# Candidate digits of the expert choice in PSUM, and the last expert's down sums in two banks with one gating operation each

## What was changed

The four digits lie in a PSUM bank (bank 5, which nothing else uses during the choice) and no longer in SBUF. For the last expert, the down sums of the second half of its tokens go into bank 3 and those of the first half stay in bank 1. TensorE signals after each half. VectorE first puts bias times gate into the result tile, ahead of the sums, and then makes each half's result as sum times gate plus that, in one operation. GpSimd scatters each half when it is ready, where before it waited for both.

```diff
--- before.py
+++ after.py
@@ -2774,7 +2774,7 @@
         cnt, off, need = s.sb("cnt", [P, 2], F32R), s.sb("off", [P, 4]), s.sb("need", [P, 1])
         chosen = s.sb("chosen", [P, 1])
 
-        cnts, digit = s.sb("cnts", [P, 4], F32R), s.sb("digit", [P, 4], U32)
+        cnts, digit = s.sb("cnts", [P, 4], F32R), bank[5][:, 0:4].bitcast(U32)
         cur, cand, keep = s.sb("cur", [P, 1], U32), s.sb("cand", [P, 4], U32), s.sb("keep", [P, 4])
         posT = s.sb("posT", [P, E * T])
         slots = s.sb("slots", [P, P], BF16)
@@ -2799,6 +2799,10 @@
         yp = [s.sb(f"y_{n}", [P, 2, F, CAP], F32R) for n in ("hi", "lo")]
         tb, db = bank[0], bank[1]
         ub = [bank[4], bank[5], lb]
+
+        def down_sum(e, h):
+            return bank[3][:, 0:D] if e == E - 1 and h == 1 else db[:, h * D:(h + 1) * D]
+
         bl = s.sem("biases_loaded")
         gl = [s.sem(f"gathered{i}") for i in range(3)]
         (tturned, gts, ghs, gls, yhs, yls, ups, gelus, downs, biased, gated, scattered) = (s.sem(n) for n in (
@@ -2882,10 +2886,13 @@
                                             bass.IndirectOffsetOnAxis(ap=idx[:, e, h:h + 1], axis=0)).then_inc(gl[u], 16)
 
             def scatter(e):
-                pool.wait_ge(gated, (e + 1) * CT)
+                if e < E - 1:
+                    pool.wait_ge(gated, (e + 1) * CT)
                 if e >= 1:
                     pool.wait_ge(scattered, 16 * e * CT)
                 for h in range(CT):
+                    if e == E - 1:
+                        pool.wait_ge(gated, e * CT + h + 1)
                     pool.indirect_dma_start(out, bass.IndirectOffsetOnAxis(ap=idx[:, e, h:h + 1], axis=0),
                                             res[:, e % 2, h, :], None, compute_op=ALU.add).then_inc(scattered, 16)
 
@@ -2968,10 +2975,11 @@
                 for h in range(CT):
                     for j in range(F):
                         for p_, (a, b) in enumerate(PASSES):
-                            mm = pe.matmul(db[:, h * D:(h + 1) * D], yp[a][:, e % 2, j, h * P:(h + 1) * P],
+                            mm = pe.matmul(down_sum(e, h), yp[a][:, e % 2, j, h * P:(h + 1) * P],
                                            ew.w2T[b][:, e % 2, j * D:(j + 1) * D], start=j == 0 and p_ == 0,
                                            stop=j == F - 1 and p_ == 2)
-                mm.then_inc(downs, 1)
+                    if h == CT - 1 or e == E - 1:
+                        mm.then_inc(downs, 1)
 
             tokens(0)
             for e in range(E):
@@ -3050,7 +3058,7 @@
             dve.wait_ge(gturned, 1)
             step(dve.tensor_copy(G[:, :], bank[0][:, 0:P]))
             for k in range(STEPS):
-                step(dve.scalar_tensor_tensor(cand[:, :], digit[:, :], 2 * (STEPS - 1 - k), cur[:, 0:1].broadcast_to([P, 4]),
+                step(dve.scalar_tensor_tensor(cand[:, :], digit, 2 * (STEPS - 1 - k), cur[:, 0:1].broadcast_to([P, 4]),
                                               ALU.logical_shift_left, ALU.bitwise_or))
                 for j in range(1, 4):
                     ins = dve.tensor_scalar(hit[:, j - 1, :], G[:, :], cand[:, j:j + 1].bitcast(F32), 0.0, ALU.is_ge, ALU.add,
@@ -3161,7 +3169,14 @@
                     mark(e + AHEAD + 1)
                 if e >= 1:
                     gated_result(e - 1)
-            gated_result(E - 1)
+            u, last = (E - 1) % 2, E - 1
+            dve.wait_ge(scattered, 16 * CT * (last - 1))
+            for h in range(CT):
+                step(dve.tensor_scalar(res[:, u, h, :], b2[:, last, :], cgate[:, last, h:h + 1], None, ALU.mult))
+            for h in range(CT):
+                dve.wait_ge(downs, last + h + 1)
+                dve.scalar_tensor_tensor(res[:, u, h, :], down_sum(last, h), cgate[:, last, h:h + 1], res[:, u, h, :],
+                                         ALU.mult, ALU.add).then_inc(gated, 1)
 
 
 SHORT = {
```

## What the kernel has to compute

```python
tok = x.reshape(-1, d)                                # 2048 x 256
gate = jax.nn.softmax(tok @ Wgate.T, axis=-1)         # 2048 x 8
vals, idx = jax.lax.top_k(gate.T, k_cap)              # k_cap = 2048 / 8 = 256
...
g = _ln(tok[idx_flat], mlp_g, mlp_b).reshape(k_cap, E, d)
y = jnp.einsum('ked,ehd->keh', g, fc1s) + b1s         # up, 256 -> 1024
y = jax.nn.gelu(y, approximate=True)
y = jnp.einsum('keh,edh->ked', y, fc2s) + b2s         # down, 1024 -> 256
y = y * w[..., None]                                  # by the gate
tok = tok.at[idx_flat].add(y.reshape(-1, d))
```

## Baseline

| what | value |
|---|---|
| time, median of 3 runs | 1924.94 us (1920.02 to 1927.59) |
| span of the profiled execution | 1917.0 us |
| busy in the span | PE 92%, DVE 75%, ACT 60%, POOL 40% |
| `cand` operation, 15 of them, shortest / median / longest | 161 / 665 / 1171 ns |
| granted TensorE clock, 1742 to 1797 us / 1797 to 1817 / 1817 to 1900 | 0.50 / 0.76 / 1.00 |
| PE busy, 1840 to 1900 us | 59.02 of 60 us |
| last scatters (from 1885 us on): issue to landing, median | 3.8 us |
| first gather of tokens starts, after its indices | 1788.77 us |

### Profiler output for the unedited kernel

How to read it: one execution, slowest core, us unless ns; L and a number is a source line. 1 busy time by engine, 2 the same in 40 slices (tenths; PEclk the granted TensorE clock), 3 DMA queues, 4 the chain that set the end, 5 groups by cost and what they waited for, 6 DMA issues and landing times. The chain is left out here.

```text
span 1917.0 us, 37457 instructions
## 1 busy us (share of the span) xinstructions
PE 1760.7 (92%) x14461; PEld 1165.1 (61%) x14461; DVE 1443.5 (75%) x2470; ACT 1152.2 (60%) x2061; POOL 758.3 (40%) x674
## 2 busy tenths in 40 slices
PE   7998999898999999998989699999999999893697
PEld 5766589697533333346767455566666666492597
DVE  5666745754769999987887688788888888566795
ACT  3332333533158888876567577777777777533485
POOL 3465620364131402001565555554455445305143
PEclk9999999999759999999999899999999999996699
DMA  5001000201523211212669945455556655126363
GB/s 163 1 1 28 1 15 1 67 1 50 176 70 99 57 43 41 67 31 91 208 190 274 254 111 122 113 121 122 118 116 144 156 144 123 34 89 192 107 195 58
DMA packets 196193, 191.28 MB, mean 100 GB/s; under 512 B 64496, under 2 KB 154352, under 8 KB 195760
## 3 DMA queue, kind: packets, MB, share of 16 engines
q1 hardware_dynamic: 190768, 180.50, 35.2%
q0 software_dynamic: 3072, 4.20, 1.3%
q10 hardware_dynamic: 2176, 4.19, 0.6%
HBM read 121.20 MB, written 67.37 MB: 98 GB/s over the span
## 5 line engine op out<-in xcount | busy, mean ns | idle before, releaser
L1624 POOL TENSOR_SCALAR l3h_prob<-l3h_prob,l3h_inv 128x1024 f32<-128x1024 f32 x256 | 283.4, 1119 | 285.3 <-DVE l3h_inv L1584 285.3
L1824 DVE TENSOR_REDUCE l2h_nm<-l2h_rowb 128x1 f32<-128x1024 f32 x256 | 302.4, 1217 | 27.9 <-PE l2h_rowb L1756 27.4
L1577 DVE TENSOR_REDUCE l3h_nmax<-l3h_score 128x1 f32<-128x1024 f32 x256 | 309.3, 1213 | 12.7 <-PE l3h_score L1514 8.2
L1875 ACT ACTIVATE l2h_pT<-l2h_score 128x512 f32<-128x512 f32 x512 | 273.8, 597 | 56.4 <-PE l2h_score L1772 38.1
L1607 ACT ACTIVATE l3h_prob<-l3h_score,l3h_nmax 128x1024 f32<-128x1024 f32 x256 | 282.3, 1112 | 2.9 <-DVE l3h_nmax L1577 2.7
L1539 PE MATMUL l3h_out<-l3h_pT,l3h_vs 128*64 128x512 f32 x1024 | 247.3, 604 | 0.8 <-ACT l3h_osb L1600 0.8
L1569 DVE COPY l3h_pT<-l3h_ring 128x512 f32<-128x512 f32 x256 | 175.5, 686 | 96.3 <-PE l3h_ring L1527 96.3
L1571 ACT ACTIVATE l3h_pT<-l3h_ring 128x512 f32<-128x512 f32 x256 | 154.0, 602 | 140.0 <-PE l3h_ring L1527 140.0
L1527 PEld LDWEIGHTS l3h_ring<-ident,l3h_prob 64*128 64x128 f32 x4096 | 158.9, 138 | 127.1 <-POOL l3h_prob L1624 111.5
L1527 PE MATMUL l3h_ring<-ident,l3h_prob 64*128 64x64 f32 x4096 | 176.2, 225 | 9.7 <-POOL l3h_prob L1624 8.0
L1786 PE MATMUL l2h_out<-l2h_pT,l2h_vs 128*32 128x256 f32 (+1 forms) x1792 | 163.0, 438 | 0.0
(11 more groups left out here) (482 smaller groups left out, 4201.3 us busy)
## 6 DMA issues: line engine op xcount, KB each, us to landing
q3first<-l_q SPq DMA_DIRECT2D x64, 256.0 KB, 4.5
l3h_Q<-l_q SPq DMA_DIRECT2D x64, 256.0 KB, 4.4
l_q<-l3qkv_hi SPq DMA_DIRECT2D x16, 512.0 KB, 5.2
l_q<-l3qkv_lo SPq DMA_DIRECT2D x16, 512.0 KB, 4.6
l_k<-l3qkv_hi SPq DMA_DIRECT2D x16, 512.0 KB, 4.2
l_k<-l3qkv_lo SPq DMA_DIRECT2D x16, 512.0 KB, 3.4
k3first<-l_k SPq DMA_DIRECT2D x64, 128.0 KB, 4.5
l3h_vs<-l_v SPq DMA_DIRECT2D x32, 256.0 KB, 2.9
```

Source lines behind the costliest of these rows:

```text
L1577: dve.tensor_reduce(self.nmax[:, g % 4:g % 4 + 1], self.score[g % 2][:, :], AX.X, ALU.max, negate=True).then_inc(self.maxes, 1)
L1624: pool.tensor_scalar(self.prob[:, q, :], self.prob[:, q, :], self.inv[:, q:q + 1], self.vscale, ALU.mult, ALU.mult).then_inc(self.scaled, 1)
L1824: dve.tensor_reduce(self.nm[:, mr % 2, at:at + 1], self.rowb[h][:, :], AX.X, ALU.max, negate=True).then_inc(self.maxes, 1)
L1875: act.activation(self.pT[:, g % 4, h, c * C:(c + 1) * C], self.score[v % 3][:, :], ACT.Exp).then_inc(self.exps, 1)
```

## Timing with the edit

Change in run time: -0.41%.

Over 20 runs the changed kernel took 1919.47 us (median, 1903.13 to 1924.52), against 1926.89 us for the kernel before (20 runs). One of those took 3319.16 us and is left out of the ratio; the others lie between 1916.61 and 1929.61 us. The ratio is 0.9959, with a 95% interval of 0.9944 to 0.9975: 0.41% faster, or 7.9 us (4.8 to 10.8 us). The two medians lie 7.4 us apart. The forecast was 1919.3 us and a gain of 5.6 us.

A forecast was written before the change was run, and what follows sets the result against it. The prediction took a VectorE chain to bound the choice and the scatters the very end, with TensorE nearly gapless between. 4.6 us plus 1.0 us gave 5.6 us: 1924.94 - 5.6 = about 1919.3 us, between 1914.5 and 1924.5 us.

The forecast's parts named there:

- The choice: VectorE's chain: the candidates' operation, with digits in PSUM, falls to 0.17 us each, 1.01 + 7 x 0.51 = 4.6 us off.
- Passing through to the end: Between choice and tail TensorE runs nearly without a gap (59.02 of 60 us busy), so time won reaches the end.
- The tail: Last expert's scatters: the last two start at 1906.6 and 1908.5 us, not 1907.58 and 1909.44 us, giving 1.0 us.
- the shorter gating: Last expert: its gain is hidden behind the wait for the scatters of the expert before to land, about 1906.3 us.
- The rivals named in the forecast: Candidates still wait, or the clock's rise takes the gain back; ends at 1926 us; no chance of their own given.
- The digits' place: Rival in the choice: candidates wait with GpSimd whatever memory the digits lie in; no chance of its own given.
- The clock's rise: Rival: a change in the clock's rise (0.50 until 1797 us) takes back the chain's gain; no own chance given.

## Review

### Why the prediction was right, and what it left out

The main cause of the gain is a wait that went away: in eight of 15 steps of the choice, an operation of VectorE that read two SBUF tiles was held up until GpSimd's operation under way ended. With one operand in PSUM it is not, and the choice is 4.5 us shorter.

**The choice: right, and the main cause.** The forecast was that the operation that makes the four candidates would drop to 0.17 us in every step once one of its two operands was in PSUM, and so take 4.6 us off a chain in which each step waits for the last. It dropped to 0.16 us in all 15 steps, and the choice went from 35.05 to 30.51 us, 4.5 us less. With the digits alone moved and the last expert as before, the kernel took 1918.88 us against 1925.99 us, ratio 0.9962 (0.9946 to 0.9978), which is nearly the whole 0.9959 of the full change. That ratio also holds the effect of the tiles' addresses, told below; the choice by itself was 4.5 us shorter in that run too (30.52 us).

The trace of before already held both halves of the argument. While GpSimd worked, the operation with two SBUF operands took 0.68 us, and its twin of the same size with one operand in PSUM (the one that keeps the best candidate) took 0.17 us. Two runs turned that into a cause. With the digits left in SBUF and the other operand moved to PSUM, the wait also vanished (choice 30.55 us). With GpSimd's 16 operations of 1.23 us merged into 4 of 4.5 us, four operations took 2.7 to 2.9 us in place of eight of 0.67 to 1.17 us, each ending within 0.03 us of a GpSimd operation, and the choice took 40.79 us. So VectorE waits for the end of the GpSimd operation under way, not for a share of an access.

That also explains why the seven later waits of before were all alike. A step takes 1.94 us without a wait. Stretched to the end of a GpSimd operation it takes two of them, 2 x 1.23 = 2.46 us, measured 2.45 us. The next step therefore meets GpSimd at the same point again: 0.51 us lost each time.

The Trainium skill, page "SBUF — State Buffer", section "Who interferes with whom", states that a VectorE instruction with two SBUF inputs contends with a GpSimd instruction that reads SBUF, and its section "SBUF: two separate sides" that whichever of the two starts first holds the shared ports for its whole instruction. The ends of the waits in the run with long GpSimd operations agree, to 0.03 us. The first of these sections also says that a VectorE instruction with at most one SBUF input, outside the two-port modes, does not contend, and the 0.16 us of all 15 candidates beside a busy GpSimd agrees.

**Passing through to the end: right, with less certainty than stated.** The forecast took TensorE to run nearly without a gap between the choice and the tail. From the found value to the first up matmul both kernels take 20.02 us: the gathers, which waited for their indices alone, simply moved up. The experts behind took no longer for the earlier start (101.87 us before, 100.53 us after). But TensorE does wait there, and by varying amounts: for the tokens of the seventh expert 1.14 us in the trace of after and not at all in that of before. The forecast had read the lack of gaps from one stretch of 60 us of the kernel before, in which that wait did not occur.

**The tail: right in size (1.0 us forecast, 1.1 us measured), too generous to one of its parts.** With the tail changed alone, the kernel measured 1925.93 against 1925.99 us, ratio 0.9997 (0.9982 to 1.0011), so no gain shows in the time itself (anything from 3.5 us faster to 2.1 us slower fits). Its trace shows the stretch from the last but one expert's down sums to the last scatters fall from 8.47 to 7.25 us. The forecast took the landing of the previous expert's scatter as the new limit, and in that run the chain of waits names it (3.56 us of DMA, ending 0.27 us before the scatter starts). But it called the shorter gating hidden and gave the 1.0 us to scattering each half alone. In the changed kernel the first half is ready at 1893.57 us and its scatter starts at 1896.38 us, while the second half is ready at 1896.32 us. A scatter that waited for both could have started about 0.28 us later, the step seen before between the last gating and the scatter: at some 1896.6 us. By that estimate scattering the halves apart is worth 0.2 us here, and the rest of the 1.1 us comes from one gating operation after the last sum in place of four, with 0.1 us from the next point. In the trace with the tail changed alone the same estimate gives 0.4 us (scatter at 1916.41 us, second half ready at 1916.57 us). The parts of the tail were not run apart.

**Left out: where the other tiles lie.** The forecast took TensorE's work between choice and tail as unchanged. Removing the digits' tile moved every later tile of the stage down by 32 bytes, and an expert's 48 down matmuls then took 5.60 us in place of 5.76 us, and two whole experts 23.00 us in place of 23.47 us. Two runs show that this is the addresses and not the shorter choice. With the digits in PSUM and an idle tile in their old place it was 5.76 us, and with the digits in SBUF but allocated last it was 5.60 us. How much of this reaches the end is seen best in two traces that differ in the idle tile alone and in which the granted clock takes the same course: the expert stage takes 100.84 us with the old addresses and 99.76 us with the lower ones, 1.1 us less. That is under the 1.6 us that 0.235 us for each of seven experts would make, because in the middle of the stage TensorE waits for other work anyway: from the second to the third expert's down sums the two take 13.89 and 13.87 us, with a wait for VectorE that grows from 0.64 to 0.82 us. The mean expert stage of four traces in each layout differs by 1.4 us (101.76 and 100.32 us), but the two layouts overlap and the clock fell back in three traces of the one and two of the other.

**The sum.** 4.5 us for the choice, 1.1 us for the addresses and 1.1 us for the tail make 6.7 us. Counted from the start of the choice, the two traces of before and after differ by 7.0 us. The measured gain is 7.9 us, with an interval of 4.8 to 10.8 us that holds both this sum and the 5.6 us of the forecast. The forecast's 1919.3 us was close to the measured 1919.47 us partly because it started from a median of before that was 2 us lower (1924.94 us) than the one of the longer measurement (1926.89 us).

The rivals named in the forecast did not happen. The digits' place did matter. The clock's rise did not take the gain back: the granted clock went from 0.50 to 1.00 between 3.4 and 4.0 us after the first up matmul in all four traces with the short choice, and between 3.0 and 6.1 us after it in the four others.

**Still open:** which of the moved tiles sets the matmuls' pace, and by what mechanism. Both the down sums, for which a moved tile is the loaded operand, and the up sums, for which a moved tile is the streamed one, became faster (median 283 ns to 280 and 281 ns). In the up sums the weight load went from 192 to 188 ns too, although the tile that it loads had not moved. No run moved one tile alone.

### What to carry to other kernels

A tiny VectorE operation in a serial loop costs what it waits for. If one is much longer than a twin of the same size, look at what memory each operand is in and what GpSimd does at that moment; one operand in PSUM took the wait away here, whichever of the two it was. Where that cannot be done, the length of GpSimd's operations sets the loss: each step that was held up lost 0.51 us beside operations of 1.23 us, and over 2.5 us beside operations of 4.5 us. When a tile is added or removed, compare the duration of untouched matmuls at full clock in both traces before crediting a gain to the change itself; an idle tile in the old place, or allocating the tile last, tells the two apart. Where executions scatter by more than the change is worth, the sum is read stage by stage, between marks that both traces have.

### What the runs showed of the hardware that was not expected

- The pace of fp32r matmuls (128 x 256 out, each with its own weight load) depended on where the stage's tiles lie in SBUF. With the tokens' and activations' tiles at byte addresses that are multiples of 64, four traces gave 5.76 us for 48 of them; 32 bytes lower, four traces gave 5.60 us, 2.8% less, at a granted clock of 1.00 in both. Where the engine waited for other work, this pace brought nothing. The median weight load went from 192 to 188 ns and the median matmul from 283 to 280 or 281 ns.
- VectorE and GpSimd can lock into step: with GpSimd operations of 1.23 us, a 1.94 us step of VectorE was stretched to exactly two of them, again and again, until GpSimd's work ran out.
- GpSimd's rests took 4.5 us as one operation on 128x2048 and 4.9 us as four on 128x512.
- What lies ahead of the choice started it anywhere between 1737.95 and 1753.42 us in eight traces, with the same code up to that point. That spread of 15 us is twice the gain.
